# Two attention layers on one core: maxima handed over per four heads in the second, and a new order of steps within a round

## The diff under test

In layer 1 the maxima are handed over in four steps of four heads each (`L.shifts = 4`, `L.heads = 4`); layer 0 keeps two steps of eight heads. In layer 1 the first score of the first block comes behind 24 max units where it was 44. In both layers a round is laid out anew: two pairs of score and max unit, the first side steps, the V product, two pairs, the second side steps; and the side steps stand in other rounds.

```diff
--- before.py
+++ after.py
@@ -58,7 +58,7 @@
 
 
     rounds = 4 * per_quad
-    lead = 48 if rope else 44
+    lead = 48 if rope else 24
     plan = []
 
     def chunks(b, *which):
@@ -81,18 +81,19 @@
         plan += maxima(0, 8) + guards(1) + maxima(8, 16) + chunks(1, 0) + maxima(16, 32) + [("shift", 0, 0)] + chunks(1, 1) + [("stack", 1, 0)]
         plan += maxima(32, lead)
         slots = [
-            lambda b: ([], [("guard", b + 2, 0)], []),
-            lambda b: ([("heads", b - 1, 3)], [("guarded", b + 2, 0)], [("guard", b + 2, 1)]),
-            lambda b: ([("out", b - 1, 0)], [("guarded", b + 2, 1)], [("chunk", b + 1, 2)]),
-            lambda b: ([("shift", b, 1)], [("turn", b + 1, 2)], [("proj", b - 1, 0)]),
-            lambda b: ([("heads", b, 0)], [("clamp", b + 1, 2)], [("mend", b - 1, 0), ("proj", b - 1, 1)]),
-            lambda b: ([("chunk", b + 1, 3)], [("turn", b + 1, 3)], [("mend", b - 1, 1)]),
-            lambda b: ([("clamp", b + 1, 3), ("stack", b + 1, 1)], [("norm", b - 1, 0)], [("pick", b + 1, 0)]),
-            lambda b: ([("heads", b, 1)], [("gate", b + 1, 0), ("norm", b - 1, 1)], [("gate_v", b + 1, 0)]),
-            lambda b: ([("gate_p", b + 1, 0)], [("gate_m", b + 1, 0)], [("chunk", b + 2, 0)]),
-            lambda b: ([("turn", b + 2, 0)], [("shift", b + 1, 0)], [("clamp", b + 2, 0)]),
-            lambda b: ([("heads", b, 2)], [("chunk", b + 2, 1)], [("turn", b + 2, 1)]),
-            lambda b: ([("clamp", b + 2, 1), ("stack", b + 2, 0)], [("value", b + 1, 0)], [("value", b + 1, 1)]),
+            lambda b: ([], [("chunk", b + 1, 2)]),
+            lambda b: ([("heads", b - 1, 3)], [("turn", b + 1, 2)]),
+            lambda b: ([("out", b - 1, 0), ("clamp", b + 1, 2)], [("chunk", b + 1, 3)]),
+            lambda b: ([("shift", b, 1)], [("turn", b + 1, 3)]),
+            lambda b: ([("clamp", b + 1, 3), ("stack", b + 1, 1), ("heads", b, 0)], [("proj", b - 1, 0), ("guard", b + 2, 0)]),
+            lambda b: ([("guarded", b + 2, 0), ("guard", b + 2, 1), ("pick", b + 1, 0)],
+                       [("mend", b - 1, 0), ("proj", b - 1, 1), ("guarded", b + 2, 1)]),
+            lambda b: ([("mend", b - 1, 1)], [("gate", b + 1, 0)]),
+            lambda b: ([("heads", b, 1), ("norm", b - 1, 0), ("gate_v", b + 1, 0)], [("chunk", b + 2, 0)]),
+            lambda b: ([("gate_p", b + 1, 0), ("gate_m", b + 1, 0), ("norm", b - 1, 1)], [("turn", b + 2, 0)]),
+            lambda b: ([("clamp", b + 2, 0), ("shift", b + 1, 0)], [("chunk", b + 2, 1)]),
+            lambda b: ([("heads", b, 2)], [("turn", b + 2, 1)]),
+            lambda b: ([("clamp", b + 2, 1), ("stack", b + 2, 0), ("value", b + 1, 0)], [("value", b + 1, 1)]),
         ]
 
         ahead = {0: [("fetch", 0, 0)], 3: [("split", 0, 0), ("split", 0, 1)], 4: [("logits", 0, 0), ("split", 1, 0)],
@@ -103,27 +104,27 @@
     else:
         plan += [("xt", 0, 0), ("xt", 0, 1)] + chunks(0, 0, 1) + [("stack", 0, 0)]
         plan += chunks(0, 2, 3) + [("stack", 0, 1), ("value", 0, 0), ("value", 0, 1), ("xt", 1, 0), ("xt", 1, 1)]
-        plan += maxima(0, 32) + [("shift", 0, 0)] + maxima(32, lead)
+        plan += maxima(0, 16) + [("shift", 0, 0)] + maxima(16, lead)
         slots = [
-            lambda b: ([("chunk", b + 1, 0)], [], []),
-            lambda b: ([("heads", b - 1, 3)], [], [("chunk", b + 1, 1)]),
-            lambda b: ([("out", b - 1, 0), ("stack", b + 1, 0)], [], []),
-            lambda b: ([("proj", b - 1, 0)], [], []),
-            lambda b: ([("proj", b - 1, 1)], [], [("chunk", b + 1, 2)]),
-            lambda b: ([("heads", b, 0)], [], [("norm", b - 1, 0)]),
-            lambda b: ([("shift", b, 1)], [], [("norm", b - 1, 1)]),
-            lambda b: ([("chunk", b + 1, 3)], [], []),
-            lambda b: ([("value", b + 1, 0), ("stack", b + 1, 1)], [], []),
-            lambda b: ([("heads", b, 1)], [], []),
-            lambda b: ([("value", b + 1, 1)], [], []),
-            lambda b: ([("xt", b + 2, 0)], [], []),
-            lambda b: ([("xt", b + 2, 1)], [], []),
-            lambda b: ([("heads", b, 2)], [], []),
-            lambda b: ([("shift", b + 1, 0)], [], []),
-            lambda b: ([], [], []),
+            lambda b: ([], [("chunk", b + 1, 0)]),
+            lambda b: ([], [("heads", b - 1, 3), ("shift", b, 1)]),
+            lambda b: ([], [("out", b - 1, 0)]),
+            lambda b: ([], [("proj", b - 1, 0)]),
+            lambda b: ([], [("proj", b - 1, 1)]),
+            lambda b: ([("norm", b - 1, 0)], [("heads", b, 0), ("shift", b, 2)]),
+            lambda b: ([("norm", b - 1, 1)], [("chunk", b + 1, 1), ("stack", b + 1, 0)]),
+            lambda b: ([], []),
+            lambda b: ([], [("chunk", b + 1, 2)]),
+            lambda b: ([], [("heads", b, 1), ("shift", b, 3)]),
+            lambda b: ([], [("chunk", b + 1, 3), ("stack", b + 1, 1)]),
+            lambda b: ([], [("value", b + 1, 0)]),
+            lambda b: ([], [("value", b + 1, 1)]),
+            lambda b: ([], [("heads", b, 2), ("shift", b + 1, 0)]),
+            lambda b: ([], [("xt", b + 2, 0), ("xt", b + 2, 1)]),
+            lambda b: ([], []),
         ]
 
-        ahead = {r: [("convert", r - 6, 0)] for r in range(6, 6 + F_CH)}
+        ahead = {r: [("convert", r - 8, 0)] for r in range(8, 8 + F_CH)}
         ahead[0] = [("fetch", 0, 0)]
         after = [[("split", 0, 0), ("split", 0, 1)], [("split", 1, 0), ("split", 1, 1)], [("split", 2, 0), ("split", 2, 1)]]
     taken = set(plan)
@@ -131,11 +132,11 @@
         for r in range(rounds):
             side = [[step for step in part if 0 <= step[1] < B and step not in taken] for part in slots[r](b)]
             if b == B - 1:
-                side[2] += ahead.get(r, [])
+                side[1] += ahead.get(r, [])
             units = maxima(64 * b + lead + 2 * (32 * r // rounds), 64 * b + lead + 2 * (32 * (r + 1) // rounds))
             before = [("pv", (b * rounds + r - 1) // rounds, (r - 1) % rounds)] if b or r else []
-            plan += [("score", b, 4 * r)] + units[0:1] + side[0] + [("score", b, 4 * r + 1)] + units[1:2] + side[1]
-            plan += [("score", b, 4 * r + 2)] + units[2:3] + before + [("score", b, 4 * r + 3)] + units[3:4] + side[2] + units[4:]
+            plan += [("score", b, 4 * r)] + units[0:1] + [("score", b, 4 * r + 1)] + units[1:2] + side[0] + before
+            plan += [("score", b, 4 * r + 2)] + units[2:3] + [("score", b, 4 * r + 3)] + units[3:4] + units[4:] + side[1]
     plan += [("pv", B - 1, rounds - 1)] + after[0] + [("heads", B - 1, 3)] + after[1] + [("out", B - 1, 0)] + after[2]
     for i in range(2):
         plan += [("proj", B - 1, i)] + [("mend", B - 1, i)] * rope
@@ -305,7 +306,7 @@
 
 
         park = nc.dram_tensor("park", (2, 2, 2, D, T), f32).ap()
-        park_m = nc.dram_tensor("park_m", (2, 2, 8, T), f32).ap()
+        park_m = nc.dram_tensor("park_m", (2, H, T), f32).ap()
         park_c = nc.dram_tensor("park_c", (B, E_N, T), f32).ap()
 
 
@@ -325,6 +326,8 @@
             r = n == 0
             L = Phase()
             L.n, L.rope, L.per_quad, L.rounds = n, r, per_quad, 4 * per_quad
+            L.shifts = 2 if r else 4
+            L.heads = H // L.shifts
             L.plan = attention_plan(per_quad, r)
             L.use = misc_uses(L.plan)
             L.misc_ready = sem(f"l{n}_misc_ready")
@@ -350,7 +353,7 @@
             L.stacked = [sem(f"l{n}_stacked{i}") for i in range(2)]
             L.parked = [sem(f"l{n}_parked{i}") for i in range(2)]
             L.shift_parked = sem(f"l{n}_shift_parked")
-            L.shifted = [sem(f"l{n}_shifted{i}") for i in range(2)]
+            L.shifted = [sem(f"l{n}_shifted{i}") for i in range(L.shifts)]
             if r:
                 L.wv, L.wo = w0[:, 4], w0[:, 5]
 
@@ -499,10 +502,11 @@
                                                  heads[odd][:, :, first:]).then_inc(L.stacked[j], 16)
                     if kind == "shift":
                         sp.wait_ge(*read(L, L.use[kind, b, j]))
-                        sp.dma_start(park_m[b % 2, j], nm_t[j][:].bitcast(f32)).then_inc(L.shift_parked, 16)
-                        sp.wait_ge(L.shift_parked, 16 * (2 * b + j + 1))
-                        sp.dma_start(qs[b % 2][48:113:64, 4 * j:4 * j + 4, :].bitcast(f32),
-                                     park_m[b % 2, j].rearrange("(p o) t -> o p t", o=2)).then_inc(L.shifted[j], 16)
+                        hs, pairs = slice(L.heads * j, L.heads * (j + 1)), slice(L.heads // 2 * j, L.heads // 2 * (j + 1))
+                        sp.dma_start(park_m[b % 2, hs], nm_t[j % 2][0:L.heads, :].bitcast(f32)).then_inc(L.shift_parked, 16)
+                        sp.wait_ge(L.shift_parked, 16 * (L.shifts * b + j + 1))
+                        sp.dma_start(qs[b % 2][48:113:64, pairs, :].bitcast(f32),
+                                     park_m[b % 2, hs].rearrange("(p o) t -> o p t", o=2)).then_inc(L.shifted[j], 16)
 
             attention(L0)
             sp.wait_ge(L0.pv_done, L0.rounds * B)
```

(17 more changed lines are left out.)

## The computation

```python
# layer 0
x = _layernorm(x + attention_with_rotation_and_key_mask(x))
x = _layernorm(x + mixture_of_32_experts_top_8(x))
# layer 1
q, k, v = heads(x @ wq.T + bq), heads(x @ wk.T + bk), heads(x @ wv.T + bv)
scores = jnp.einsum('bhqd,bhkd->bhqk', q, k) / jnp.sqrt(Hd)
weights = jax.nn.softmax(scores, axis=-1)
out = jnp.einsum('bhqk,bhkd->bhqd', weights, v)
x = _layernorm(x + merge(out) @ wo.T + bo)
x = _layernorm(x + silu(x @ Wg.T) * (x @ Wu.T) @ Wd.T)
```

## Baseline

| | before |
|---|---|
| median of 3 runs | 1347.87 us (1339.3 to 1354.29) |
| profiled execution | 1346.5 us, span 1344.7 us |
| mean granted TensorE clock | 0.911 of full speed |
| TensorE (PE) busy | 1170.6 us, 87% |
| VectorE (DVE) busy | 820.4 us, 61% |
| ScalarE (ACT) busy | 479.6 us, 36% |
| share of the chain that ended last | PE 68%, DVE 15%, DMA 5% |

### Profiler output for the unedited kernel

How to read it: one execution, slowest core, us unless ns; L and a number is a source line. 1 busy time by engine, 2 the same in 40 slices (tenths; PEclk the granted TensorE clock), 3 DMA queues, 4 the chain that set the end, 5 groups by cost and what they waited for, 6 DMA issues and landing times.

```text
span 1344.7 us, 16280 instructions
## 1 busy us (share of the span) xinstructions
PE 1170.6 (87%) x5872; PEld 753.0 (56%) x5872; DVE 820.4 (61%) x1674; ACT 479.6 (36%) x866; POOL 179.1 (13%) x121
## 2 busy tenths in 40 slices
PE   5589898989867899999999998669798989899996
PEld 2243343435436788888888887433343333268885
DVE  3465576575857666665765656466677778545444
ACT  0014454545422322222222222104465757742221
POOL 5411131121013000110110100410000000010000
PEclk9678998989558999999999999757899989999999
DMA  6631323331012332223223121073525253000000
GB/s 217 100 60 31 67 52 64 49 64 37 1 40 65 103 88 97 92 64 98 87 64 102 61 63 34 32 125 61 98 56 96 56 94 113 2 0 17 8 9 31
DMA packets 51601, 87.35 MB, mean 65 GB/s; under 512 B 11169, under 2 KB 20929, under 8 KB 50113
## 3 DMA queue, kind: packets, MB, share of 16 engines
q1 hardware_dynamic: 51520, 86.32, 26.8%
HBM read 68.57 MB, written 17.72 MB: 64 GB/s over the span
## 4 chain that ended last, share of the span: by engine, by line
PE 68%; DVE 15%; DMA 5%; ACT 3%; issue 3%; POOL 3%; SPq 2%; DVEq 0%; POOLq 0%; ACTq 0%
PE bank L1277 23%; PE bank L1286 13%; PE bank L1239 8%; PE bank L1224 8%; PE bank L1164 6%; DVE mx L966 4%; DMA ks<-park 3%; PE bank L1205 3%; SPq L498 2%; PE bank L1189 2%; PE bank L1249 1%; ACT probs L675 1%; PE bank L1268 1%; PE bank L1111 1%; DMA park<-st_lo 1%
## 5 line engine op out<-in xcount | busy, mean ns | idle before, releaser
L966 DVE TENSOR_REDUCE mx<-bank 128x1 f32<-128x307 f32 (+1 forms) x512 | 270.5, 575 | 94.9 <-PE bank L1205 93.0
L675 ACT ACTIVATE probs<-bank 128x512 f32<-128x512 f32 (+1 forms) x448 | 247.9, 593 | 193.6 <-PE bank L1224 191.0
L1205 PE MATMUL bank<-ks,qs 48*128 48x308 f32 (+1 forms) x512 | 203.5, 481 | 50.8 <-DMA ks<-park 29.9
L1224 PE MATMUL bank<-qs,ks 64*128 64x512 f32 (+1 forms) x448 | 189.9, 493 | 18.3 <-ACT probs L675 18.1
L1224 PEld LDWEIGHTS bank<-qs,ks 64*128 64x128 f32 (+1 forms) x448 | 74.5, 186 | 187.5 <-ACT probs L675 132.7
L1277 PE MATMUL bank<-x_th,m_hi 128*128 128x512 f32 x384 | 152.8, 398 | 6.6 <-DVE prod L1031 6.6
L716 ACT ACTIVATE silu<-bank 128x512 f32<-128x512 f32 x96 | 57.4, 598 | 282.6 <-PE bank L1277 282.5
L1277 PE MATMUL bank<-x_th,m_lo 128*128 128x512 f32 x384 | 152.2, 396 | 0.0
L1277 PE MATMUL bank<-x_tl,m_hi 128*128 128x512 f32 x384 | 150.8, 393 | 0.0
L1205 PEld LDWEIGHTS bank<-ks,qs 48*128 48x128 f32 x512 | 92.0, 206 | 96.4 <-DVE mx L966 50.3
L1031 DVE TENSOR_TENSOR prod<-bank,silu 128x512 f32<-128x512 f32 x96 | 66.2, 690 | 123.0 <-PE bank L1277 122.9
(11 more groups left out here) (166 smaller groups left out, 1672.6 us busy)
## 6 DMA issues: line engine op xcount, KB each, us to landing
qs<-park SPq DMA_DIRECT2D x96, 128.0 KB, 4.4
c_wide<-park_c SPq DMA_DIRECT2D x64, 192.0 KB, 2.8
m_raw<-in_moe SPq DMA_DIRECT2D x8, 1152.0 KB, 6.6
c_wide<-park_c SPq DMA_DIRECT2D x64, 128.0 KB, 2.9
park<-st_hi SPq DMA_DIRECT2D x24, 256.0 KB, 2.0
park<-st_lo SPq DMA_DIRECT2D x24, 256.0 KB, 2.3
ks<-park SPq DMA_DIRECT2D x48, 128.0 KB, 7.6
c_wide<-park_c SPq DMA_DIRECT2D x64, 64.0 KB, 2.7
```

Source lines behind the costliest of these rows:

```text
L675: nc.scalar.activation(probs[0:n, s % P_RING, :], score_b[s % SCORE_N][0:n, :], ACT.Exp, scale=HD ** -0.5).then_inc(L.exp_done, 1)
L966: V.reduce_max(mx[:, par, qt, h:h + 1], max_b[n % MAX_N][:, first:], AX).then_inc(L.max_done, 1)
L1205: mm(max_b[n % MAX_N][:, first:], qs[b % 2][rows, h // 2, qt * P:(qt + 1) * P], ks[b % 2][rows, h // 2, first:], start=True, stop=True).th ...
L1224: mm(score_b[s % SCORE_N][0:n, :], ks[b % 2][rows, h // 2, at:at + n], qs[b % 2][rows, h // 2, :], start=True, stop=True).then_inc(L.score ...
```

## Measured

New time over old: 1.0179, so slower.

The changed kernel took 1364.74 us (median of 4 runs, 1364.41 to 1366.75) beside 1345.45 us (median of 4) for the kernel before: a ratio of 1.0179, 95% interval 1.0147 to 1.0212. It is 1.8% slower; the two medians by themselves are 19.3 us, 1.4%, apart.

The account below looks back on a forecast made before the run. TensorE was taken to bound layer 1's attention at 3.11 us a round. Start gain, added handovers and waiting summed as -10 + 6 + 1.5, about -3 us, to 1345 us; range 1328 to 1360 us, 8 times in 10.

Parts of the forecast that it names:

- 1 to 2 us of waiting: Layer 1's first and last blocks: a handover has only two bare rounds, 6.2 us, before its scores; 1.5 us in the sum.
- The gain at the start: Start of layer 1: 20 max units leave the place ahead of the first score, which comes 10 us sooner.
- Maxima inside a round are nearly free: Layer 1's attention: rounds take 3.11 us with or without maxima; those ahead of the first score cost 0.60 us each.
- 6 us for eight more handovers: Layer 1: each added handover brings four transposes, 1.01 us at the low clock; 6 us estimated for all eight.
- The waits for the stacked keys stay about the same: Layer 1: 22.6 us in four waits stay, as the stack and its first user both move later, with fewer projections between.
- The new order leaves the round at 3.1 us: Layer 1's rounds: the new order leaves four scores between two V products, so a round stays at 3.1 us.
- The first layer was put at plus or minus 3 us: Layer 0: only side steps move there, put at plus or minus 3 us.
- The named way to slower: Layer 0: bundled side steps delay maxima 0.5 us in each of 48 rounds, ending near 1368 us; over 1% slower: 0.14.

## Afterwards

### Why the prediction was wrong

Forecast were 1345 us, a small gain of about 3 us, and 1328 to 1360 us as the range. Measured were 1364.74 us, 1.8% slower.

The main cause is the eight handovers that layer 1 has more. The forecast charged 6 us for them and 1 to 2 us of waiting. Added alone (the lead of 44 units, the order and all other places as before, every maximum but the first block's long reduced) they made the kernel 1.19% slower (0.76 to 1.62%), some 16 us. The trace of it has 5.8 us more of transposes, 6.3 us of waits for the handovers' DMAs where there were none, and a granted clock of 0.92 for 0.95 in layer 1's attention. In the changed kernel a second part comes on top: the shorter lead leaves two rounds, where it was three, between the last maximum that a handover needs and the first score that needs the handover, and each handover stands directly behind its last max unit. TensorE stood 17.7 us for maxima at the handovers (before 1.1 us), and moving them half a round later took the ratio from 1.018 to 1.0105. That this part costs time is shown by this pair alone: with the stacking DMAs of the keys and queries three rounds earlier, the same move took these waits from 12.8 to 1.7 us and left the median where it was (1354.03 and 1353.85 us). That kernel was still 1.03% slower than the kernel before (0.74 to 1.32%), with the waits for maxima and those for the keys inside the rounds gone. Layer 1's change alone cost 1.08% (0.62 to 1.54%), its gain at the start included. The rest is layer 0: its change alone cost 0.39% (0.07 to 0.71%).

- The gain at the start (10 us forecast): right in size. From the first max unit to the first score it went from 28.1 to 18.7 us, 9.4 us. But 2.33 us of the 18.7 are a wait that was not foreseen. The forecast took the 7.9 us between transposes and first score as the most that a handover needs. In the kernel before TensorE was filling them with max units; now the handover's first DMA stands 4.3 us behind a stack (the twelve DMAs that write the keys and queries of eight heads) and lands within 4.45 us for 1.47.
- Maxima inside a round are nearly free, and a bare round, one without side steps, stays at 3.1 us: right; in the last block of the changed kernel V products still start 3.1 us apart.
- 6 us for eight more handovers, worked out from their transposes: right for the transposes, whose busy time rose by 5.1 us, and wrong as the price of the handovers, which was some 16 us when they were added alone. This term of the sum failed first. It took a handover for work of TensorE, and left out its DMAs and where they stand in the queue.
- "1 to 2 us of waiting" for the handovers in the first and last blocks: this failed as well. It counted the way from the transposes to the score (7.9 us) against two bare rounds, but not the way from the last max unit to the transposes. A lead of 24 units, 16 used up by one handover, puts each handover directly behind the product of its last maximum, with the reduction still to come. Every one of the 16 waited: eleven 0.7 to 0.8 us, three 2.3 us, where VectorE did a normalization first, the first 1.1 us, as before, and one 1.4 us. The DMA part was short too: 3.3 us inside the rounds, at the first scores of the second, third and fourth blocks, each time behind a handover that was issued 3.0 to 3.9 us after a stack. Together about 20 us of waits in the trace for 1.5; in time, 9 us came back when the handovers moved, or nothing, as said above.
- The clock was left out. The granted clock of layer 1 from its first score to its last V product went from 0.95 to 0.92 in the profiled executions. The same layer 1 beside the layer 0 of before was traced at 0.95, in the fastest of its four executions, and took 283.4 us for 290.4, with 43.5 us of idle time for 44.3: some 7 us of the profiled difference come and go with the clock. TensorE idled 28.5 us in this stretch before, 44.3 us after, and 58.5 us (327.3 less 268.8 busy) in the variant of layer 1's change with the old order of steps, whose clock was 0.87. The Trainium skill, "TensorE: Matmul & The Clock Gate", section "What's actually happening", says that the clock follows how busy the engine has been; the order of these three agrees. The total of idle time does not settle it, though: 0.92 beside 0.95 are for the same steps, and the four handovers alone had 34.9 us idle at 0.92.
- The waits for the stacked keys stay about the same: right, 22.6 us before and 24.3 us after. But they are not a fixed cost of their own. They behave like the rest of a given time: when the handovers' waits were taken out they rose to 28.8 us, and when the stack was moved three rounds ahead they fell to the 8.8 us of the start, while the waits for the handovers' DMAs, now behind the stack's, rose from 3.7 to 21.8 us.
- The new order leaves the round at 3.1 us: right for bare rounds. With side steps it matters more than was said: layer 1's change with the side steps last in the old order was 3.79% slower, in the new one 1.08%. In the new order two scores lie between each pair of gaps, and in the old one three and one; scores waited 33.1 us for the exponentials there, for 6.7 us in the changed kernel.
- The first layer was put at plus or minus 3 us and at nothing in the sum: its change alone cost about 5 us of the 19. The named way to slower, side steps that hold up its maxima by 24 us, came half true: the waits came, 7.5 to 29.9 us, but most of the time did not follow.

What stays open: how the 16 us of the eight handovers divide between their number, their place behind a stack and the clock, what in layer 0 costs its 5 us, and why the waits for maxima cost time in one pair of kernels and none in the other.

### What to carry to other kernels

A shorter lead gains its length once, at the start; what it takes is slack in every round that follows, so count the whole way from the producer's last product to the consumer (product, reduction, handover, both DMAs) and not only the handover's part. The price of one more handover isn't its busy time on the engine that sets the pace: add its DMAs, and look at what stands ahead of them in the queue. A wait that a trace shows need not come back as time when it is removed; here it did once, and once it did not. With two banks between two engines, spread the gaps so that as much lies before as behind each; and a small, urgent DMA should not stand behind a batch of large ones in the same queue.

### What the runs showed of the hardware

The first DMA of a handover (4 or 8 rows of 512 values) landed within 1.39 to 1.48 us where the last stack lay 13 us or more back, in all such handovers of layer 1 in the kernels before and after. Issued 2.8 to 4.3 us behind a stack's twelve DMAs (128 KB each, from the same engine) it took 3.7 to 6.6 us, and directly behind them up to 8.9 us. A stack isn't all that can delay it: with the four handovers alone one took 4.3 us, 30 us after a stack. The twelve took the sync engine 5.4 us to issue alone, about 0.45 us each. The same instructions of layer 0 took between 285.2 and 292.6 us in four executions, with TensorE's busy time between 256.1 and 261.3 us and a granted clock of 0.88 to 0.86: a difference of 2.6% in a stage, some 5 of its 7 us in the busy time.
